# A state-space scan whose segment sums come from cumulated sums in bf16 parts, and a router with its copies and a bias moved

**Profile.** How to read it: one execution, slowest core, us unless ns; L and a number is a source line. 1 busy time by engine, 2 the same in 40 slices (tenths; PEclk the granted TensorE clock), 3 DMA queues, 4 the chain that set the end, 5 groups by cost and what they waited for, 6 DMA issues and landing times. The chain is left out here.

```text
span 1359.7 us, 34258 instructions
## 1 busy us (share of the span) xinstructions
PE 1132.5 (83%) x9746; PEld 793.5 (58%) x9747; DVE 973.6 (72%) x2254; ACT 856.7 (63%) x2054; POOL 587.5 (43%) x662
## 2 busy tenths in 40 slices
PE   5799994677999994556998998989998687999991
PEld 4367773557999992222333433333334657999991
DVE  4688865685666665759898997979971685666666
ACT  4788883435666663541887887868887534666660
POOL 0277774235777771102222222222222235777771
PEclk9699997588999996665999998989999787999996
DMA  4000000341111113852112111211200351111116
GB/s 118 1 2 0 0 2 16 124 156 36 50 52 50 50 50 116 235 163 62 27 28 51 27 28 37 41 28 29 48 5 2 119 177 32 50 52 50 50 53 193
DMA packets 80997, 81.96 MB, mean 60 GB/s; under 512 B 15890, under 2 KB 65682, under 8 KB 80886
## 3 DMA queue, kind: packets, MB, share of 16 engines
q1 hardware_dynamic: 66422, 56.92, 15.0%
q0 software_dynamic: 10240, 21.52, 5.5%
q10 hardware_dynamic: 4224, 2.10, 0.5%
HBM read 51.20 MB, written 29.23 MB: 59 GB/s over the span
## 5 line engine op out<-in xcount | busy, mean ns | idle before, releaser
L2133 DVE TENSOR_REDUCE ag_cand<-ag_pM 128x8 f32<-128x1024 f32 (+2 forms) x288 | 339.0, 1220 | 33.9 <-PE ag_pM L1952 19.7
L2089 ACT ACTIVATE ag_Pt<-ag_pS 128x512 f32<-128x512 f32 x576 | 309.5, 601 | 83.5 <-PE ag_pS L1978 77.4
L1978 PE MATMUL ag_pS<-a_q,a_k 51*128 51x512 bf16 (+3 forms) x768 | 189.2, 338 | 10.1 <-issue 9.0
L1952 PE MATMUL ag_pM<-a_k,a_q 48*128 48x128 bf16 (+3 forms) x1152 | 174.9, 292 | 16.2 <-DVE ag_cand L2133 10.8
L2018 PE MATMUL ag_pO<-ag_Pt,a_vg 128*32 128x256 f32 (+2 forms) x2304 | 181.0, 397 | 0.4 <-POOL ag_Pt L1907 0.4
L1907 POOL TENSOR_SCALAR_AFFINE_SELECT ag_Pt<-ag_Pt 128x512 f32<-128x512 f32 (+1 forms) x96 | 75.6, 789 | 230.6 <-ACT ag_Pt L2089 229.3
L707 POOL DMA_INDIRECT f_xg<-h_rows,f_source x152 | 147.7, 971 | 62.5 <-issue 44.5
L1978 PEld LDWEIGHTS ag_pS<-a_q,a_k 51*128 51x128 bf16 x768 | 56.7, 95 | 139.1 <-ACT ag_Pt L2089 113.3
L1410 DVE SCALAR_TENSOR_TENSOR f2e_act_r<-f2e_pA,f2e_w,f2e_gl 128x128 f32<-128x128 f32 x228 | 66.0, 345 | 36.4 <-ACT f2e_gl L1364 35.3
L1410 DVE SCALAR_TENSOR_TENSOR f1e_act_r<-f1e_pA,f1e_w,f1e_gl 128x128 f32<-128x128 f32 x228 | 65.9, 345 | 34.4 <-ACT f1e_gl L1364 34.3
L1276 POOL DMA_INDIRECT results<-f2e_yb,f_row x76 | 75.9, 999 | 32.2 <-issue 21.7
(11 more groups left out here) (347 smaller groups left out, 2544.6 us busy)
## 6 DMA issues: line engine op xcount, KB each, us to landing
f_W<-in_We SPq DMA_DIRECT2D x8, 1152.0 KB, 11.1
qk_parts<-a_part SPq DMA_DIRECT2D x16, 384.0 KB, 3.2
a_q<-qk_parts SPq DMA_DIRECT2D x28, 192.0 KB, 3.7
a_k<-qk_parts SPq DMA_DIRECT2D x28, 192.0 KB, 4.6
f_We<-in_We SPq DMA_DIRECT2D x8, 576.0 KB, 12.7
all_big<-results SPq DMA_DIRECT2D x16, 256.0 KB, 3.2
qk_parts<-a_part SPq DMA_DIRECT2D x16, 256.0 KB, 3.5
f2e_back<-results SPq DMA_DIRECT2D x16, 256.0 KB, 5.6
```

The lines of the kernel that those rows point to most:

```text
L1952: t = nc.tensor.matmul(pM[p][:, r, at * P:(at + count) * P], q[s][rows, j, qt * P:(qt + 1) * P], k[s][rows, j, first * P:(first + count) * ...
L1978: return nc.tensor.matmul(out[:, at * P:at * P + n], k[s][lanes, j, kt * P:(kt + 1) * P], q[s][lanes, j, tiles.start * P:tiles.stop * P], ...
L2089: nc.scalar.activation(Pt[u % UNIT_SLOTS][:, r, :], pS[slot][:], ACT.Exp, scale=SCALE).then_inc(s_taken, 1)
L2133: nc.vector.tensor_reduce(out, src, AX, ALU.max).then_inc(m_taken, 1)
```

**Starting point.**

- median of 3 runs: 1360.8 us
- the profiled execution: own time, span: 1361.48 us, 1359.7 us
- busy over the span: PE, DVE, ACT, POOL: 83%, 72%, 63%, 43%
- the f32 product into pD, L367, two instructions a unit, x64: 34.1 us
- the bf16 product into pD, L368, x32: 12.4 us
- GpSimd's ma, L642, x32: 33.2 us
- GpSimd's bias add in f1, L837, x8: 10.1 us
- GpSimd's product of 128x256 f32, L655, mean: 0.728 us
- DMA qk_parts<-a_part, issue to landing: 3.2 us

**Computes.**

```python
dt = softplus(dt + dt_bias)
A = -exp(A_log)                                  # 4 heads
# per token t and head: h = h * exp(dt_t * A) + dt_t * x_t outer B_t;  y_t = h @ C_t
y = ssd_scan(dt, A, x, B, C) + D * x
y = y * silu(z)
y = y * rsqrt(mean(y * y) + eps) * norm_w
u = u + y @ W_out
...
ys = geglu(xf @ Ws1 + bs1) @ Ws2 + bs2           # shared expert, every token
logits = (xf @ Wr + br) / 1.5                    # 12 experts, best two
w = softmax(top_val)                             # the two weights add up to 1
yr = sum over the two: w_e * (geglu(xf @ We1[e] + be1[e]) @ We2[e] + be2[e])
x = x + ys + yr
```

**Modification.** The segment sums of a unit become differences of cumulated sums. Once, GpSimd splits `a` into a high part on a coarse grid and the rest, TensorE multiplies both by `le`, ScalarE copies the 128x256 sums out, and GpSimd cuts each into three bf16 parts; these go to DRAM and come back by chunk in two layouts, `seg_i` (stationary) and `seg_t` (moving), each of 48 rows, in double buffers. A unit's f32 product with K=128 is then one bf16 product with K=48; the bf16 product with `far` stays, and GpSimd's `ma` goes. Before the loop GpSimd issues 4 of the loads of the first chunk and SyncE the others. Some small preparations go from VectorE to GpSimd. The norm's root and reciprocal move from the start of f1's router to the end of the scan.

In the router `h_copy` of a round comes straight behind its `normalised`, ahead of the next round's `deviations`. `bs2` is added to the experts' `be2` (one GpSimd addition of 128x1536) instead of to X (eight of 128x512), in both routers; `be2` is loaded first for it.

The diff, cut to its core:

```diff
@@ -29,6 +29,12 @@
 XS_FORMS = 3
+GRID = 1.5 * 2.0 ** 11
+SUM_PARTS = 3
+SEG_T = SSM_HEADS * SUM_PARTS
+SEG_ROWS = 4 * SEG_T
@@ -237,7 +242,9 @@
         xs = [sb(f"xs{s}", [P, CONV_CHUNKS, NB, P]) for s in range(2)]
-        ma = sb("ma", [P, 2, SSM_HEADS, P])
+        parts = sb("parts", [P, 2, SUM_PARTS, P], BF16)
+        seg_i = sb("seg_i", [SEG_ROWS, 2, NB, P], BF16)
+        seg_t = sb("seg_t", [SEG_ROWS, 2, NB, SSM_HEADS, P], BF16)
         decay = sb("decay", [P, 2, SSM_HEADS, P])
@@ -303,7 +319,7 @@
-        ITEMS_AHEAD, MA_AHEAD, DECAY_AHEAD, FRONT_AHEAD = NB + 3, 2, 1, 1
+        ITEMS_AHEAD, DECAY_AHEAD, FRONT_AHEAD = NB + 3, 1, 1
         BACK, GATED, TURNED, PROJECTED = 1, 2, 3, 4
@@ -337,6 +353,41 @@
+        cum_parts = sh.cum_parts
+        def load_t(eng, n, h, q, landed):
+            first = (0, SEG_ROWS - SEG_T)[q] + h * SUM_PARTS
+            eng.dma_start(seg_t[first:first + SUM_PARTS, n % 2, :, h, :],
+                          cum_parts[n, h, q].rearrange("b x t -> x b t")).then_inc(landed, 16)
+        def load_i(eng, n, landed):
+            eng.dma_start(seg_i[SEG_T:3 * SEG_T, n % 2, :, :],
+                          cum_parts[n].rearrange("h q b x t -> b (h q x) t").rearrange("b y t -> y b t")).then_inc(landed, 16)
+        LOADS_T = 2 * SSM_HEADS
+        CHUNK_LOADS = LOADS_T + 1
+        FIRST_IN = (LOADS_T // 2 + 1) * 16
+        @block.sync
+        def _(sp):
+            sp.dma_start(seg_t[:].rearrange("r s b h t -> r (s b) (h t)"),
+                         args["seg_signs"].unsqueeze(1).broadcast_to([SEG_ROWS, 2 * NB, SSM_HEADS * P])).then_inc(seg_signs, 16)
+            sp.wait_ge(seg_step, 7)
+            sp.dma_start(sh.cum_dram, parts[:].rearrange("p q x t -> p (q x t)")).then_inc(parts_out, 16)
+            sp.wait_ge(seg_signs, 16)
+            sp.wait_ge(far_ready, 3)
+            sp.wait_ge(parts_out, 16)
+            for n in range(CHUNKS):
+                if n >= 2:
+                    sp.wait_ge(decay_psum, (n - 1) * NB)
+                for h in range(SSM_HEADS if n else SSM_HEADS // 2):
+                    for q in range(2):
+                        load_t(sp, n, h, q, seg_in)
+                load_i(sp, n, seg_in)
+                sp.wait_ge(seg_in, FIRST_IN + n * CHUNK_LOADS * 16)
@@ -361,10 +412,11 @@
             def decays(unit):
-                q, k = index(unit), unit[1] % 2
-                pe.wait_ge(ma_ready, q + 1)
-                pe.wait_ge(decay_ready, q)
-                nc.tensor.matmul(pD[:], sh.gt[:], ma[:, k, :, :], start=True, stop=False)
+                n, b, s = unit
+                if b == 0:
+                    pe.wait_ge(seg_in, n * (CHUNK_LOADS * 16) + FIRST_IN)
+                pe.wait_ge(decay_ready, index(unit))
+                nc.tensor.matmul(pD[:], seg_i[:, s, b, :], seg_t[:, s, b, :, :], start=True, stop=False)
                 nc.tensor.matmul(pD[:], sh.ident_bf[:], far[:].unsqueeze(1).broadcast_to([P, SSM_HEADS, P]), start=False,
@@ -416,10 +468,14 @@
                                  start=True, stop=True).then_inc(cum_psum, 1)
+            for q, a in enumerate((a_high, a_low)):
+                pe.wait_ge(seg_step, q + 2)
+                nc.tensor.matmul(sums_T[:, q, :], a, sh.le[:], start=True, stop=True).then_inc(cum_psum, 1)
             for j in range(CONV_CHUNKS, ITEMS_AHEAD):
...
             pe.wait_ge(cum_exp, 3)
+            pe.wait_ge(seg_first, LOADS_T // 2 * 16)
             decays((0, 0, 0))
@@ -504,6 +560,8 @@
                 pre_copy((0, m, 0))
+            act.wait_ge(cum_psum, 5)
+            nc.scalar.copy(sums, sums_T).then_inc(sums_copied, 1)
             silu(0, 0)
@@ -514,7 +572,8 @@
             steps(act, step)
-            act.wait_ge(ssq_ready, CHUNKS)
+            act.wait_ge(rms_step, 1)
+            nc.scalar.activation(rms[:], ssq[:].rearrange("p b c -> p (b c)"), ACT.Sqrt).then_inc(rms_step, 1)
             act.wait_ge(proj_ready, TILES)
@@ -590,9 +649,6 @@
             nc.vector.tensor_tensor(sh.dtx[:], sh.dtx[:], sh.dt_bias[:].unsqueeze(1).broadcast_to(per_head), ALU.add).then_inc(sp_dve, 1)
-            nc.vector.memset(pre[:, :, :, 0:HIST], 0.0).then_inc(hist_clear, 1)
-            nc.vector.tensor_scalar(far[:], sh.gt[:], -FAR, None, ALU.mult).then_inc(far_ready, 1)
-            nc.vector.tensor_copy(sh.ident_bf[:], sh.ident[:]).then_inc(far_ready, 1)
             dve.wait_ge(hist_clear, 1)
@@ -620,7 +676,6 @@
             taps(3)
-            nc.vector.memset(H[:], 0.0).then_inc(h_ready, NB)
             for m in range(2):
@@ -630,18 +685,15 @@
             steps(dve, step)
+            dve.wait_ge(ssq_ready, CHUNKS)
+            nc.vector.tensor_scalar(ssq[:], ssq[:], 1.0 / D_INNER, EPS, ALU.mult, ALU.add).then_inc(rms_step, 1)
+            dve.wait_ge(rms_step, 2)
+            nc.vector.reciprocal(rms[:], rms[:]).then_inc(rms_step, 1)
+            dve.wait_ge(rms_step, 3)
...
         def _(pool):
-            def segments(unit):
-                n, b, _ = unit
-                q, k = index(unit), b % 2
-                pool.wait_ge(decay_psum, less(q, 1))
-                av = sh.a[:].rearrange("p (b c) h -> p b c h", b=NB)[:, b, ds(n, 1), :].rearrange("p a h -> p (a h)")
-                nc.gpsimd.tensor_tensor(ma[:, k, :, :], sh.le[:].unsqueeze(1).broadcast_to([P, SSM_HEADS, P]),
-                                        spread(av, P), ALU.mult).then_inc(ma_ready, 1)
             def gated(unit):
@@ -668,13 +720,37 @@
             def step(unit):
-                for stage, d in ((segments, MA_AHEAD), (gated, -GATED), (scaled, 0)):
+                for stage, d in ((gated, -GATED), (scaled, 0)):
                     if exists(at(unit, d)):
...
+            nc.gpsimd.memset(pre[:, :, :, 0:HIST], 0.0).then_inc(hist_clear, 1)
+            nc.gpsimd.tensor_copy(sh.ident_bf[:], sh.ident[:]).then_inc(far_ready, 1)
+            nc.gpsimd.tensor_scalar(far[:], sh.gt[:], -FAR, None, ALU.mult).then_inc(far_ready, 1)
+            nc.gpsimd.memset(seg_i[:], 1.0).then_inc(far_ready, 1)
+            nc.gpsimd.memset(H[:], 0.0).then_inc(h_ready, NB)
             pool.wait_ge(sp_dve, 10)
-            for b in range(MA_AHEAD):
-                segments((0, b, 0))
+            a = sh.a[:].rearrange("p t h -> p (t h)")
+            nc.gpsimd.tensor_scalar(sp_w[:], a, GRID, None, ALU.add).then_inc(seg_step, 1)
+            pool.wait_ge(seg_step, 1)
+            nc.gpsimd.tensor_scalar(a_high, sp_w[:], GRID, None, ALU.subtract).then_inc(seg_step, 1)
+            pool.wait_ge(seg_step, 2)
+            nc.gpsimd.tensor_tensor(a_low, a, a_high, ALU.subtract).then_inc(seg_step, 1)
+            pool.wait_ge(sums_copied, 1)
+            nc.gpsimd.tensor_copy(parts[:, :, 0, :], sums).then_inc(seg_step, 1)
+            pool.wait_ge(seg_step, 4)
+            nc.gpsimd.tensor_tensor(rests, sums, parts[:, :, 0, :], ALU.subtract).then_inc(seg_step, 1)
+            pool.wait_ge(seg_step, 5)
+            nc.gpsimd.tensor_copy(parts[:, :, 1, :], rests).then_inc(seg_step, 1)
+            pool.wait_ge(seg_step, 6)
+            nc.gpsimd.tensor_tensor(parts[:, :, 2, :], rests, parts[:, :, 1, :], ALU.subtract).then_inc(seg_step, 1)
+            pool.wait_ge(seg_signs, 16)
+            pool.wait_ge(parts_out, 16)
+            for h in range(SSM_HEADS // 2, SSM_HEADS):
+                for q in range(2):
+                    load_t(pool, 0, h, q, seg_first)
+            pool.wait_ge(seg_step, 7)
             pool.wait_ge(sp_dve, 12)
@@ -815,6 +890,7 @@
         def _(sp):
+            sp.dma_start(sh.W1[:, :, BE2:], args["be2"].partition_broadcast(P)).then_inc(be2_in, 16)
             for n in range(STEPS):
@@ -823,7 +899,6 @@
             sp.dma_start(sh.W1[:, :, BE1:BE2], args["be1"]).then_inc(sh.experts_in, 16)
-            sp.dma_start(sh.W1[:, :, BE2:], args["be2"].partition_broadcast(P)).then_inc(sh.experts_in, 16)
             for s in range(2):
@@ -831,10 +906,9 @@
             nc.gpsimd.tensor_copy(place_nos[:], spread(place_no_bf[:], PORTION)).then_inc(nos_ready, 1)
-            for n in range(STEPS):
-                pool.wait_ge(h_ready, n * GROUP + GROUP)
-                x = X[:, n * GROUP:(n + 1) * GROUP, :]
-                nc.gpsimd.tensor_tensor(x, x, bs2[:].unsqueeze(1).broadcast_to([P, GROUP, D]), ALU.add).then_inc(biased, 1)
+            pool.wait_ge(be2_in, 16)
+            be2 = sh.W1[:, :, BE2:]
+            nc.gpsimd.tensor_tensor(be2, be2, bs2[:].unsqueeze(1).broadcast_to([P, EXPERTS, D]), ALU.add).then_inc(nos_ready, 1)
@@ -844,6 +918,7 @@
                 pool.wait_ge(h_out[s], STEPS // 2 * 16)
+            pool.wait_ge(nos_ready, 2)
             pool.wait_ge(route, ROUTE_SOURCE)
@@ -980,21 +1055,15 @@
-            if not AFTER_ATTENTION:
-                act.wait_ge(rms_done, 1)
-                nc.scalar.activation(rms[:], sh.ssq[:].rearrange("p b c -> p (b c)"), ACT.Sqrt).then_inc(rms_done, 1)
             if AFTER_ATTENTION:
...
                 deviations(q)
-                if q >= 1:
```

(43 more changed lines are left out.)

**Estimate beforehand.** The prediction took TensorE to set the scan's pace, with ScalarE next. Its terms, -12 (scan) + 6 (start) - 8 (f1's router) - 5 (f2's), gave -19 us: 1342 us, with 1331 to 1353 us holding 8 times in 10.

**After the run.** The edit saved 1.1% of the run time.

The changed kernel took 1346.49 us (median of 4 runs, 1342.38 to 1346.80) against 1360.33 us of the kernel before on the same chip: a ratio of 0.9893 with a 95% interval of 0.9875 to 0.991, 13.8 us less. The profiled execution took 1346.80 us, its span is 1344.5 us (before 1361.48 and 1359.7 us). GpSimd is busy for 551.1 us instead of 587.5, TensorE for 1118.6 instead of 1132.5.

The account below looks back on a forecast made before the run.

Parts of the forecast that it names:

- TensorE paces the scan, so that cheaper products give 12 us: Scan: TensorE, busy 29.8 of 30 us, sets the pace; 0.35 to 0.45 us a unit, 12 us for 32 units.
- the reading of ScalarE's load as an average: Scan: ScalarE's 26 of 30 us taken as 4.1 us a unit, so at most 0.6 becomes 0.35 to 0.45 us.
- The start costs 6 us: Scan's start: splits, GpSimd passes, store and loads bring the first product at about 63.5 us, 6 us later, delaying everything behind.
- The norm's root moves without gain: Norm's root, moved by the change: no gain claimed, and no term for it in the sum.
- The routers give 8 and 5 us, by the copies and the bias together: Routers: rounds fall from 10.35 to about 7.5 us without both delays; 8 us gained in f1, about 5 in f2.
- the credit to the bias: Routers: four residual adds take 3.11 us while GpSimd adds the bias, against 1.1 us elsewhere; removing this helps shorten rounds.

**Why the prediction was right in its sum and wrong in its terms.**

The forecast was 1342 us with a range of 1331 to 1353; 1346.49 us lies inside it, on the forecast side. The main cause of the gain is the order of ScalarE's copies in the routers: with it alone the kernel took 1346.05 us where the kernel before took 1359.54 beside it, 13.5 of the 13.8 us. The scan's rewriting adds some 5 us on top of it (1340.59 us for the two, against 1359.97), and with the bias move, the third part, the time is 1346.49 us again.

- **TensorE paces the scan, so that cheaper products give 12 us.** Right for half of the units only. The change took 0.43 us from two units of each chunk of four and nothing from the other two: 7.8 us from the first to the last decay (the exponential of each unit) instead of 12. The step that failed is the reading of ScalarE's load as an average (26 of 30 us), with its bursts counted as 0.2 us off every unit's 0.6. In every chunk it has one that sets the pace of two units: a table load, four silus, copies, and a second table load ahead of the next exponential. The timeline of the changed kernel:

```profile
144.59 0.60 ACT L517 ACTIVATE m_decay<-m_pD 128x512 f32<-128x512 f32 x1 [0.94 <-PE m_pD L420]
...
146.21 1.28 ACT L504 ACT_TABLE_LOAD   x1
...
147.50 2.19 ACT L504 ACTIVATE m_xs<-m_acc 128x512 f32<-128x512 f32 x4
...
151.34 1.28 ACT L517 ACT_TABLE_LOAD   x1
...
152.63 0.60 ACT L517 ACTIVATE m_decay<-m_pD 128x512 f32<-128x512 f32 x1
...
153.38 0.37 PE L419 MATMUL m_pD<-m_seg_t,m_seg_i 48*128 48x512 bf16 x1 [0.24 <-DMA m_seg_i<-cum_parts]
```

  Between the two exponentials lie 8.04 us, before as after, and ScalarE has no pause in them. The wait for a load beside the last row is not what held that product: the load is one for a later chunk, and the product writes pD again only once the exponential has read it, which ended at 153.23 us. With silu replaced by a copy in both kernels, which drops both table loads, all distances of the fifth chunk lie between 3.7 and 5.3 us in the changed kernel and the change takes 1.74 us off that chunk instead of 0.88; that pair took 1352.66 and 1335.14 us, 17.5 us apart instead of 13.8. So ScalarE's burst is why those two units did not shrink, and that pair shows it. The Trainium skill, ScalarE: Activation LUTs, "What ACT_TABLE_LOAD costs", gives about 1283 ns for the load; the rows agree, with 1.28 us. It adds a drain of about 1.38 us for every switch; here the silu starts 1.29 us after the load does, with the activation ahead of it ending at 146.19 us, so the measurement decides: in this stream a switch costs the load alone.

- **The start costs 6 us.** Wrong: with the chain of splits, store and loads that comes before the first product, the first decay came 0.2 us later. GpSimd's four passes took 2.4 us instead of 3, the store 1.9 us instead of 3.2 and the loads 4.9 us instead of 6. Above all the start was not waiting for the segment sums before the change either: GpSimd had its two `ma` ready at 49.4 us and the product began at 58.50 us, behind a projection that TensorE started at 56.64 us when VectorE's convolution let it. The new chain ran beside that; the product began 1.1 us later and the pair of products took 1.2 us less. With silu left out of both kernels, when ScalarE is quicker, 2.1 us of the chain show.

- **The norm's root moves without gain.** Too kind: by the timelines it costs 2.0 us, though no run moves it alone. Its latency used to hide the border of two blocks and a GpSimd copy. Now the root is there 0.5 us sooner, but 0.95 us of idle time and the copy beside the first residual adds (2.77 us for four instead of 1.24) lie open behind it and cost 2.4 us.

- **The routers give 8 and 5 us, by the copies and the bias together.** The mechanism of the copies was right: in the kernel before VectorE stood idle for 2.01 and 1.50 us in a round for the logits of the round before, and the early copies alone brought all of f1's rounds to the 7.5 us that were forecast for both. The forecast took the round of 10.35 us for all three, while the first had 7.50 us already, so the rounds gave 5.7 us by the copies. In the whole change f1's three rounds gave 9.1 us instead of 8 (28.2 to 19.1 us), f2's router 1.9 us instead of 5. The step that failed is the credit to the bias. GpSimd's additions to X do lengthen VectorE's in f1 (3.11 us against 1.12 for four), and without them f1's rounds are 5.7, 7.7 and 5.8 us; but the one long addition that replaces them stops VectorE for 2 us at the head of each router, where nothing overlaps, and in f2 there was little to win, since each residual add takes 0.67 to 0.69 us there, beside a GpSimd addition and without one. Alone the move gives 1.3 us; on top of the copies it raises the medians by 3.8 us (1346.05 to 1349.86 us), on top of the copies and the scan's part by 5.9 us (1340.59 to 1346.49 us), which is 3.5 and 4.3 us by the ratios to the kernel before on the same chip. The 2 us at the head of each router are shown, and so are 3.4 us won in f1's three rounds. Together they leave a cost of about 1 us; where the rest of the medians' 4 us comes from is open, since the rounds of f2 went with the granted clock (22.5 us at 0.70, with the move and without, 19.3 us at 0.91). The Trainium skill, SBUF — State Buffer, "Who interferes with whom", says that a VectorE instruction with two SBUF inputs contends with a GpSimd instruction that reads SBUF, and calls the pair of ports that they share an exclusive lock. The trace agrees: the merge with two SBUF inputs took 2.12 us and ended at 227.28 us, the addition at 227.25 us, while the statistics with one input took their usual 0.87 us beside it.

The sum was near because misses cancelled. In the profiled executions the lead is 7.5 us at the scan's last decay (forecast 6: a scan 4 us too good and a start 6 us too dear), loses 1.2 us at the scan's last products and 3.9 us from there to the first normalised tile (2.0 us for the moved root, 1.9 us for the long addition), gains 11.5 us in the rest of f1's router (forecast 8), loses 0.8 us up to f2, and gains 1.9 us there (forecast 5) and 0.2 us behind: 15.2 us of 1359.7, beside 13.8 us by the medians and 19 forecast. That the time fell inside the range rests on this luck in part.

**What to carry to other kernels.**

Where one engine is busy for 99% and the next for 87%, look for the second one's bursts before counting a gain for every step: list the distances between the same instruction of successive steps, and those that do not belong to the busiest engine will not shrink. A copy that releases another engine's work belongs straight behind what it copies, not behind the next wait of its own engine; that single reordering was worth 1%. Many short additions in idle places can be cheaper than one long one at the head of a stage (some 4 us here by the medians, likely and not certain, of which the timelines account for 1), and parts of a change should be timed apart and in pairs: here the quickest kernel, 1340.59 us, was the change without its bias move.

**What the runs showed of the hardware that was not expected.**

A GpSimd addition of 128x1536 (3.16 to 3.25 us) held a VectorE operation of 0.17 us until its end in every router that has it: for 2.12 and 2.27 us in the whole change, 2.62 and 2.23 us with the bias move alone, 3.07 and 2.15 us with the copies and the bias move. A bf16 product of 512 columns with 48 rows was followed by the next after 0.32 us at full clock, not after the 0.22 us that the last one of the pair shows, so of 0.85 us the change could win at most 0.53, and it won 0.43. TensorE's last output products of the scan ran at half clock in the profiled execution of the whole change (1.20 us for four, granted clock 0.50 from 212.5 to 216 us), and the lead shrank from 7.5 to 6.4 us there. With the same scan the four took 0.68 us in the executions of the scan alone and of the scan with the copies (granted clock 0.97 and 1.00 over them), so this loss belongs to the execution and not to the change.
